# Layer norm ahead of the layers: all sequences' centers, squares and sums first, one root for the last three

### What is the reference?

```python
def _layernorm(x, axis=-1, eps=1e-05):
    m = jnp.mean(x, axis=axis, keepdims=True)
    v = jnp.var(x, axis=axis, keepdims=True)
    return (x - m) / jnp.sqrt(v + eps)

x = x + ga * _L0_attn_ref(h, ...)
h = _layernorm(x, axis=-1) * (1 + cb) + sb
x = x + gb * _L0_ffn_ref(h, ...)          # six layers of attention and feed-forward
```

### What was edited?

Centers, squares and sums of sequences 1, 2 and 3 are put ahead of the rounds. One inverse root over 128x12 elements takes the place of three over 128x4. Inside the rounds stay only the spreading by TensorE, now for all three at round 2, and the scaling by VectorE at rounds 9, 17 and 25, where it was. `inverse_root` is not changed. On ScalarE the squares of sequence 1 come ahead of the shift of unit 0, those of 2 and 3 behind it.

```diff
--- before.py
+++ after.py
@@ -720,9 +720,8 @@
 HALF_AT = (0, 1)
 FFN_AT = {"shift": 80, "center": 83, "square": 84, "sum": 84, "root": 84, "spread": 88, "scale": 89, "gate0": 91, "gate1": 95, "gate2": 96, "gelu": 99,
           "up0": 100, "up1": 101, "up2": 104, "down": 108, "add": 109}
-NORM_ONE = {1: 1, 2: 9, 3: 17}
-NORM_STEP = {"center": 0, "square": 1, "sum": 3, "root": 4, "spread": 7, "scale": 8}
-NORM_STEPS = 9
+NORM_SPREAD, NORM_SCALE = 2, {1: 9, 2: 17, 3: 25}
+NORM_ENDS = (0, B - 1)
 TABLES = (2, 3, 0, 1)
 UNIT_STEPS = 110
 SPLIT_AT = {2: 13, 3: 31, 0: 39, 1: 40, 4: 56, 5: 59}
@@ -732,7 +731,7 @@
 def rounds():
 
     for r in range(UNIT * (UNITS_TF - 1) + UNIT_STEPS):
-        now = [("norm", b, r - first) for b, first in NORM_ONE.items() if 0 <= r - first < NORM_STEPS]
+        now = [("spread", b, 0) for b in NORM_SCALE if r == NORM_SPREAD] + [("scale", b, 0) for b, at in NORM_SCALE.items() if r == at]
         for m in range(UNITS_TF * PARTS):
             s = r - UNIT * (m // PARTS) - PART_FIRST - PART * (m % PARTS)
             if 0 <= s < PART_STEPS:
@@ -1032,64 +1031,75 @@
     c.A.e.activation(t.tab[:, j, :], c.psum[:, 4 + n, :], ACT.Copy).then_inc(*t.tab_kept.by(j))
 
 
-def norm_one_tensor(c, t, b, s):
-
+def norm_center(c, t, b):
+
+    c.PE.e.matmul(c.psum[:, b, :], c.center[:, :], c.xT[:, b, :], start=True, stop=True).then_inc(*t.n_centered.by(b))
+
+
+def norm_squares(c, t, b):
+    A, ps = c.A, c.psum[:, b, :]
+    A.wait_ge(*t.n_centered.on(b))
+    if b >= 2:
+        A.wait_ge(*t.n_summed.on(b - 2))
+    A.e.activation(c.sq4[2 + b % 2][:, :], ps, ACT.Square)
+    A.e.activation(t.z[:, b, :], ps, ACT.Copy).then_inc(*t.n_squared.by(b))
+
+
+def norm_sums(c, t, b):
     PE, ps = c.PE, c.psum[:, b, :]
-    if s == NORM_STEP["center"]:
-        PE.e.matmul(ps, c.center[:, :], c.xT[:, b, :], start=True, stop=True).then_inc(*t.n_centered.by(b))
-    if s == NORM_STEP["sum"]:
-        PE.wait_ge(*t.n_squared.on(b))
-        for k in range(TPB):
-            last = PE.e.matmul(ps[:, k:k + 1], c.sq4[2 + b % 2][:, k * P:(k + 1) * P], c.ones[:, 0:1], start=True, stop=True)
-        last.then_inc(*t.n_summed.by(b))
-    if s == NORM_STEP["spread"]:
-        PE.wait_ge(*t.n_rooted.on(b))
-        for k in range(TPB):
-            last = PE.e.matmul(ps[:, k * P:(k + 1) * P], c.rstd[:, b, k:k + 1].to_broadcast([P, P]), c.ident[:, :], start=True, stop=True)
-        last.then_inc(*t.n_spread.by(b))
-
-
-def norm_one_scalar(c, t, b, s):
-    A, ps = c.A, c.psum[:, b, :]
-    if s == NORM_STEP["square"]:
-        A.wait_ge(*t.n_centered.on(b))
-        if b >= 2:
-            A.wait_ge(*t.n_summed.on(b - 2))
-        A.e.activation(c.sq4[2 + b % 2][:, :], ps, ACT.Square)
-        A.e.activation(t.z[:, b, :], ps, ACT.Copy).then_inc(*t.n_squared.by(b))
-
-
-def norm_one_vector(c, t, b, s):
-    V, ps = c.V, c.psum[:, b, :]
-    if s == NORM_STEP["root"]:
-        V.wait_ge(*t.n_summed.on(b))
-        V.e.tensor_scalar(c.var[:, b, :], ps[:, 0:TPB], 1.0 / P, LN_EPS, ALU.mult, ALU.add).then_inc(*c.v_own.up())
-        inverse_root(c, c.rstd[:, b, :], c.var[:, b, :], c.root_t[:, 0:TPB], t.n_rooted.by(b))
-    if s == NORM_STEP["scale"]:
-        V.wait_ge(*t.n_spread.on(b))
-        V.e.tensor_tensor(t.z[:, b, :], t.z[:, b, :], ps, ALU.mult).then_inc(*t.n_scaled.by(b))
-        V.wait_ge(*t.n_scaled.on(b))
-        V.e.tensor_scalar(t.z[:, b, :], t.z[:, b, :], c.modT[:, 0, 4, b:b + 1], c.modT[:, 0, 3, b:b + 1], ALU.mult, ALU.add).then_inc(*t.normed.by(b))
+    PE.wait_ge(*t.n_squared.on(b))
+    for k in range(TPB):
+        last = PE.e.matmul(ps[:, k:k + 1], c.sq4[2 + b % 2][:, k * P:(k + 1) * P], c.ones[:, 0:1], start=True, stop=True)
+    last.then_inc(*t.n_summed.by(b))
+
+
+def norm_root(c, t, first, last):
+
+    V = c.V
+    flat = lambda x: x[:, first:last + 1, :].rearrange("p b k -> p (b k)")
+    V.wait_ge(*t.n_summed.on(last))
+    V.e.tensor_scalar(c.var[:, first:last + 1, :], c.psum[:, first:last + 1, 0:TPB], 1.0 / P, LN_EPS, ALU.mult, ALU.add).then_inc(*c.v_own.up())
+    inverse_root(c, flat(c.rstd), flat(c.var), c.root_t[:, first * TPB:(last + 1) * TPB], t.n_rooted.by(last))
+
+
+def norm_spread(c, t, b):
+    PE, ps = c.PE, c.psum[:, b, :]
+    PE.wait_ge(*t.n_rooted.on(0 if b == 0 else B - 1))
+    for k in range(TPB):
+        last = PE.e.matmul(ps[:, k * P:(k + 1) * P], c.rstd[:, b, k:k + 1].to_broadcast([P, P]), c.ident[:, :], start=True, stop=True)
+    last.then_inc(*t.n_spread.by(b))
+
+
+def norm_scale(c, t, b):
+    V = c.V
+    V.wait_ge(*t.n_spread.on(b))
+    V.e.tensor_tensor(t.z[:, b, :], t.z[:, b, :], c.psum[:, b, :], ALU.mult).then_inc(*t.n_scaled.by(b))
+    V.wait_ge(*t.n_scaled.on(b))
+    V.e.tensor_scalar(t.z[:, b, :], t.z[:, b, :], c.modT[:, 0, 4, b:b + 1], c.modT[:, 0, 3, b:b + 1], ALU.mult, ALU.add).then_inc(*t.normed.by(b))
 
 
 def transformer_tensor(c, t):
     PE, psum = c.PE, c.psum
-    norm_one_tensor(c, t, 0, NORM_STEP["center"])
+    norm_center(c, t, 0)
     table_tensor(c, t, 0)
-    norm_one_tensor(c, t, 0, NORM_STEP["sum"])
+    norm_sums(c, t, 0)
     for n in range(1, len(TABLES)):
         table_tensor(c, t, n)
-    norm_one_tensor(c, t, 0, NORM_STEP["spread"])
+    norm_spread(c, t, 0)
+    for b in range(1, B):
+        norm_center(c, t, b)
+    for b in range(1, B):
+        norm_sums(c, t, b)
     PE.wait_ge(*t.once.all())
     PE.wait_ge(*t.prepared.on(0))
     PE.wait_ge(*t.tab_kept.all())
     for now in rounds():
         for kind, n, s in now:
-            if kind == "norm":
-                norm_one_tensor(c, t, n, s)
+            if kind == "spread":
+                norm_spread(c, t, n)
             elif kind == "part":
                 part_tensor(c, t, n, s)
-            else:
+            elif kind == "unit":
                 unit_tensor(c, t, n, s)
 
 
@@ -1234,19 +1244,20 @@
 
 def transformer_scalar(c, t):
     A, psum = c.A, c.psum
-    norm_one_scalar(c, t, 0, NORM_STEP["square"])
+    norm_squares(c, t, 0)
     for n in range(len(TABLES)):
         table_scalar(c, t, n)
+    norm_squares(c, t, 1)
     A.wait_ge(*t.zeroed.on(0))
     A.wait_ge(*t.normed.on(0))
     shift_scalar(c, t, 0)
+    for b in range(2, B):
+        norm_squares(c, t, b)
     for now in rounds():
         for kind, n, s in now:
-            if kind == "norm":
-                norm_one_scalar(c, t, n, s)
-            elif kind == "part":
+            if kind == "part":
                 part_scalar(c, t, n, s)
-            else:
+            elif kind == "unit":
                 unit_scalar(c, t, n, s)
 
 
@@ -1373,15 +1384,16 @@
 
 def transformer_vector(c, t):
     V, own = c.V, c.v_own
-    for s in range(NORM_STEPS):
-        norm_one_vector(c, t, 0, s)
+    norm_root(c, t, 0, 0)
+    norm_scale(c, t, 0)
+    norm_root(c, t, 1, B - 1)
     for now in rounds():
         for kind, n, s in now:
-            if kind == "norm":
-                norm_one_vector(c, t, n, s)
+            if kind == "scale":
+                norm_scale(c, t, n)
             elif kind == "part":
                 part_vector(c, t, n, s)
-            else:
+            elif kind == "unit":
                 unit_vector(c, t, n, s)
```

More of the change, by code:

```diff
@@ L828, in transformer_setup @@
     t.split_low, t.zeroed = per("split_low", layers[1:], SPLIT_AT), one("zeroed", [0])
-    t.n_centered, t.n_squared, t.n_summed, t.n_rooted, t.n_spread, t.n_scaled, t.normed = (
-        one("norm_" + n, range(B)) for n in ("centered", "squared", "summed", "rooted", "spread", "scaled", "done"))
+    t.n_centered, t.n_squared, t.n_summed, t.n_spread, t.n_scaled, t.normed = (one("norm_" + n, range(B)) for n in ("centered", "squared", "summed", "spread", "scaled", "done"))
+    t.n_rooted = one("norm_rooted", NORM_ENDS)
     t.ring, t.ring_users = {}, []
```

### What does the profiler show before the change?

The page is one execution under the profiler, slowest core; times in us unless marked ns, Lnnn a source line. Parts: engine busy times, 40 slices in busy tenths (PEclk is TensorE's granted clock), DMA queues, the critical chain, the costliest instruction groups (busy, mean ns, idle before and its releaser), DMA issues.

```text
span 2555.2 us, 121984 instructions
## 1 busy us (share of the span) xinstructions
PE 2367.3 (93%) x53661; PEld 1739.5 (68%) x53661; DVE 1749.7 (68%) x3521; ACT 1600.4 (63%) x5055; POOL 1477.4 (58%) x1452
## 2 busy tenths in 40 slices
PE   9858999999999999999999999999889999999855
PEld 8736777777777777777777777777546666666654
DVE  4497887888878888888888877887345555555422
ACT  3226777777777777777777777777534454454322
POOL 1156676666766676667766676664137665566144
PEclk9979999999999999999999999999979999999967
DMA  4013333333333334333343333333132222222255
GB/s 90 14 32 81 80 83 95 91 82 83 94 90 88 85 83 95 93 85 83 93 95 80 86 91 80 89 85 85 36 78 51 47 47 47 48 47 47 69 193 166
DMA packets 234111, 203.55 MB, mean 80 GB/s; under 512 B 133720, under 2 KB 160230, under 8 KB 233454
## 3 DMA queue, kind: packets, MB, share of 16 engines
q1 hardware_dynamic: 227070, 181.28, 29.2%
q0 software_dynamic: 4336, 14.16, 1.7%
q10 hardware_dynamic: 2176, 0.33, 0.1%
HBM read 84.09 MB, written 16.15 MB: 39 GB/s over the span
## 4 chain that ended last, share of the span: by engine, by line
PE 68%; DVE 16%; issue 5%; POOL 3%; SPq 3%; DMA 3%; ACT 2%; POOLq 0%; ACTq 0%; DVEq 0%
PE psum L1197 8%; PE psum L1215 5%; PE psum L1223 5%; PE psum L1899 5%; PE psum L1098 5%; PE psum L1878 4%; PE psum L1884 3%; PE psum L1100 3%; PE psum L1099 3%; PE psum L1931 3%; DVE kT L1430 3%; PE psum L1921 3%; DVE rotated L1405 3%; PE psum L1174 2%; PE psum L1205 2%
## 5 line engine op out<-in xcount | busy, mean ns | idle before, releaser
L1342 ACT ACTIVATE p<-p,stat 128x64 f32<-128x64 f32 x1536 | 512.3, 336 | 38.2 <-DVE stat L1477 36.2
L1560 POOL TENSOR_TENSOR p<-p,inverse 128x512 f32<-128x512 f32 x192 | 200.3, 1043 | 461.6 <-DVE inverse L1480 460.4
L1197 PE MATMUL psum<-kT,qT 32*32 32x64 f32 x24576 | 305.5, 223 | 27.3 <-issue 25.9
L1197 PEld LDWEIGHTS psum<-kT,qT 32*32 32x32 f32 x24576 | 263.5, 103 | 78.1 <-issue 76.8
L2028 DVE TENSOR_REDUCE largest<-psum 128x1 f32<-128x512 f32 x256 | 164.9, 686 | 221.5 <-PE psum L1884 221.5
L1405 DVE SCALAR_TENSOR_TENSOR rotated<-psum,scales,rotary 128x512 f32<-128x512 f32 x384 | 271.5, 742 | 26.3 <-ACT sq L1278 26.0
L1342 ACT ACTIVATION_READ_ACCUMULATOR p<-p,stat 128x1 f32 x1536 | 289.1, 188 | 0.0
L1539 POOL TENSOR_TENSOR sq<-sq 128x512 f32<-128x512 f32 x192 | 245.3, 1277 | 46.6 <-ACT sq L1278 46.5
L1278 ACT ACTIVATE sq<-psum 128x512 f32<-128x512 f32 x384 | 213.0, 582 | 68.6 <-PE psum L1128 52.3
L1952 ACT ACTIVATE w_by_key<-psum 128x512 f32<-128x512 f32 x128 | 76.5, 597 | 245.0 <-PE psum L1899 245.0
L1215 PEld LDWEIGHTS psum<-pT,v_win 64*64 64x64 f32 x12288 | 197.0, 135 | 48.0 <-issue 40.7
(11 more groups left out here) (344 smaller groups left out, 5488.2 us busy)
## 6 DMA issues: line engine op xcount, KB each, us to landing
v_win<-v_tok SPq DMA_DIRECT2D x576, 128.0 KB
rnorm_wide<-rnorms SPq DMA_DIRECT2D x384, 64.0 KB
v_win<-v_tok SPq DMA_DIRECT2D x336, 64.0 KB
q_rows<-q_rows_all SPq DMA_DIRECT2D x32, 512.0 KB, 4.7
wqkv<-L_ffn_Wqkv SPq DMA_DIRECT2D x96, 64.0 KB, 2.4
rel_values<-sq SPq DMA_DIRECT2D x60, 64.0 KB, 2.2
wo<-L_ffn_Wo SPq DMA_DIRECT2D x48, 64.0 KB
wqkv<-L_ffn_Wqkv SPq DMA_DIRECT2D x12, 256.0 KB, 2.9
```

The source lines that it names most:

```text
L1197: last = PE.e.matmul(psum[WIN * blk:WIN * (blk + 1), f, out], q[rows, g, half, tok:tok + WIN], k[rows, g, half, tok:tok + 2 * WIN], start= ...
L1342: last = A.e.activation(p, p, ACT.Exp, bias=t.stat[:, h, 2 * g + f:2 * g + f + 1], accum_out=t.sum[:, h, g, f:f + 1])
L1560: G.e.tensor_tensor(p, p, t.inv[:, h, :, :].unsqueeze(3).to_broadcast([P, GROUPS_TF, 2, 2 * WIN]), ALU.mult).then_inc(*t.p_scaled.by(m))
```

### What were the times without the change?

| | before |
|---|---|
| median of three runs | 2559.96 us (2552.66 to 2569.27) |
| the profiled execution | 2556.95 us, span 2555.2 us |
| TensorE busy | 2367.3 us, 93% |
| VectorE busy | 1749.7 us, 68% |
| ScalarE busy | 1600.4 us, 63% |
| GpSimd busy | 1477.4 us, 58% |
| mean granted clock of TensorE | 0.963 |

### What was predicted before the run?

VectorE was taken to set the pace while the first unit is built, busy 36.57 of 40 us. Root chains of 16.9 us, less 7.9 of waits and 1.0 ahead, gain 8.0 us: 2552 us, range 2541 to 2563.

### Did it help?

The edit hardly moved the run time (-0.35%).

| | before | after |
|---|---|---|
| median of 18 runs each | 2561.56 us | 2552.57 us |
| range of those runs | 2552.18 to 2569.27 | 2543.08 to 2562.91 |
| the profiled execution | 2556.95 us | 2555.83 us |
| VectorE busy in the span | 1749.7 us | 1737.3 us |
| TensorE busy in the span | 2367.3 us | 2373.5 us |

The ratio of after to before is 0.9965, 95% interval 0.9951 to 0.998: 9.0 us less by the medians, 5 to 13 us less by the interval. The two profiled executions differ by 1.1 us only; single runs of one kernel spread over some 17 to 20 us, so the gain can't be read from that pair's ends. Where the change acts the traces do repeat to a few tenths, and there it can be read.

A forecast was written before the change was run, and what follows sets the result against it.

The forecast's parts named there:

- The size of a step: First unit's rounds: three root chains take 16.9 us out of VectorE's queue, 7.9 us return as idle, 9.0 us remain.
- Each chain hides such a wait: At each root chain, the next rotation also waits for GpSimd's second add, ending 2.6 us after the rotations before it.
- The gain was put down to the roots alone: Inside the rounds, only the three root chains leaving VectorE's queue were counted as gain: 9.0 us after hidden waits.
- The price ahead of the first unit: Ahead of the first unit, the added work mostly fits in idle time and costs 1.0 us.
- The term for the squares: Ahead of the first unit, the square of sequence 1 precedes the shift GpSimd and TensorE wait for: some 0.5 us.
- the one for the root: Ahead of the first unit, the sums and the root may push the first rotation by another 0.5 us.
- The lead is carried on: Behind the first unit's stretch no work changes, so the net gain of 8.0 us should be kept.
- The feared case: First rotation pushed to 126 us, TensorE sets the pace where units overlap; 3 us lost, kernel takes 2563 us.

### Why was the prediction right, and where two of its steps missed?

**The main cause.** The three inverse roots stood in VectorE's queue in front of rotations while the first unit was built. Two kernels that differ in the roots alone, three of four columns in the rounds or one of twelve ahead of them, reached the second unit 70.78 and 62.82 us after VectorE's gated add, the last thing ahead of the norm: 7.96 us for the roots. The times say the same. With roots and spreads back in the rounds, and centers, squares and sums left ahead of them, the kernel took 2553.85 us beside 2554.61 for the kernel before, a ratio of 0.9997 (0.9987 to 1.0008), where the whole change has 0.9965 (0.9951 to 0.998). With nothing moved, but the nine Newton operations left out of each of the three roots, the ratio was 0.9965 (0.995 to 0.9979) as well.

A lead is counted here from that gated add to GpSimd's first operation for a later unit, in one trace of each kernel, against the kernel before. At the second unit it is 8.45 us for the whole change.

**The size of a step.** It was forecast that of 5.6 us of each chain 2.6 us are no gain, since GpSimd's adds end that much after the rotations and the next rotation needs them: 9.0 us for three. (Three times 2.6 is 7.8 and not the 7.9 that was taken off, which changes nothing.) In the traces the lead grows in three steps, one at each place where a root stood, of 3.09, 3.40 and 2.91 us, 9.40 in all. The sum was right within 0.4 us, but not every part of it:

- *"Each chain hides such a wait" of 2.6 us* holds, but not as the whole account at the first chain. Between the two kernels that differ in the roots alone the steps are 2.85, 2.77 and 2.77 us, 8.39 in all, as the wait that is left is 2.7 us each time. VectorE and GpSimd set the pace there in turn: in the kernel after, the rotation of the fourth piece waits 1.53 us for GpSimd's add. In the whole change the second piece begins 3.82 us after the end of the first piece's rotations, because TensorE does all three spreads in between (4.54 us in one go), ahead of the projection that the piece needs. With each spread in the round before its scaling, 2.69 us were measured. The forecast left out where the spreads were put: 1.13 us lost. Part of that is the clock: over those 4.54 us the mean granted clock was 0.62 of full speed, and a single spread takes 2.08 us at 1.2 GHz (in the kernel before) and 1.05 at 2.4 GHz (where it stands in the round before its scaling).
- *The gain was put down to the roots alone.* The center and the squares of a sequence also stood inside a piece: its four rotations took 4.1 us in the kernel before and 2.7 without them. With roots and spreads back in the rounds this part makes the three steps 2.16 us larger and gives a lead of 1.95 us at the second unit; the forecast had it at nothing. The two misses, 1.13 us lost and 2.16 gained, have opposite signs and in part cancelled: 8.39 - 1.13 + 2.16 = 9.42, beside the 9.40 measured.

The two parts are not quite separate. In the kernel before TensorE stands idle for 4.09 us during the first root, and the spread and the center behind it then take 2.08 and 2.01 us, at granted clocks of 0.50 and 0.55 (0.50 is 1.2 GHz); in the third piece VectorE waits 0.48 us between its rotations. With the Newton operations left out TensorE is idle for 1.31 us there, the same two take 1.16 and 1.12 us at 1.00 (2.4 GHz), and the 0.48 us are gone, though no center was moved.

**The price ahead of the first unit.** Forecast 1.0 us, half for the square of sequence 1 before the shift and half for sums and root. Measured: the first rotation is 0.95 us later. With centers, squares and sums ahead of the rounds, but not the root, it is 0.21 us later than in the kernel before, so that is what they cost. With the root ahead as well and the spreads in the rounds before their scalings it is 0.62 us later, so the root costs 0.41. The other 0.33 us are the same sums of sequences 2 and 3, for which TensorE took 2.37 us in the profiled execution of the whole change, at a mean granted clock of 0.82, and 2.03 in those two, at 1.00. The term for the squares was too large, the one for the root about right, and the clock was not in it. That the root costs so little hangs on its being one: three roots in the same place cost the first rotation another 3.63 us, and the lead at the second unit falls from 8.45 to 4.87 us.

**The lead is carried on.** Net forecast 8.0 us; 8.45 us at the second unit in the traces, 9.0 us by the medians of 18 runs each. That the forecast 2552 us and the measured 2552.57 agree to a microsecond is luck: the interval of the gain is 5 to 13 us, and the median before was 2559.96 us in its first three runs and 2561.56 in 18. The feared case, in which TensorE sets the pace where units overlap and the lead is waited off, did not come: the interval of the ratio leaves no room for it, though from one trace it could not have been told. The lead at the start of each later unit drifts from execution to execution: between the two profiled runs it is 8.45 us at the second unit, 6.89 at the third, 8.03 at the eleventh and 1.73 at the last, while for the kernel with the shortened roots it is 9.08, 7.26, 5.77 and 10.34. How much of the fall between the second and the third unit is real, as all the changed kernels show some of it (0.8 to 1.8 us), stays open.

**How a small operation becomes a long one.** A root over four columns is one variance and eleven operations of 0.16 to 0.17 us, 2.3 us when nothing holds it. Inside the rounds three operations of each root took 1.18 to 1.29 us, and each of these ended when an operation of GpSimd did. The kernel before, VectorE and GpSimd:

```profile
127.50 1.29 DVE L211 TENSOR_SCALAR root_t<-var 128x4 int32<-128x4 int32 x1
128.83 1.19 DVE L213 TENSOR_SCALAR rstd<-root_t 128x4 int32<-128x4 int32 x1
130.05 1.18 DVE L221 TENSOR_TENSOR root_t<-rstd 128x4 f32<-128x4 f32 x1
131.26 0.16 DVE L223 SCALAR_TENSOR_TENSOR root_t<-root_t,var 128x4 f32<-128x4 f32 x1
...
127.48 1.28 POOL L1545 TENSOR_TENSOR kT<-kT,rotated 128x512 f32<-128x512 f32 x1
...
129.95 1.25 POOL L1539 TENSOR_TENSOR sq<-sq 128x512 f32<-128x512 f32 x1
```

GpSimd's first add ends at 128.76 and the shift at 128.79; the sum of squares ends at 131.20 and the third operation at 131.23. The Trainium skill, "SBUF — State Buffer", section "Who interferes with whom", says that VectorE and GpSimd share a pair of ports, and that where VectorE needs it, with two inputs in SBUF or in a mode that uses both of its ports, the one that comes second "fully blocks" for the whole of the other's instruction. These rows agree: an operation of 0.16 or 0.17 us that comes behind a GpSimd operation ends 0.03 us after it. The root gets through one operation for each one of GpSimd's here, so it lasts as long as GpSimd's three and then needs its own rest. In the kernel after, the one root begins at 122.16 us, after GpSimd's split has ended (121.16), and meets none. That place is part of the gain: of three roots put there one by one, the first began beside the split and took 3.8 us.

### What carries over to other kernels?

A chain of small dependent operations on VectorE costs most where it stands beside GpSimd's work and in front of what the next stage waits for; look for a stretch in which VectorE idles and GpSimd is silent, and put it there once, over all columns, since an operation on twelve columns took 0.17 us here and one on four 0.16. Count as gained only what the next wait doesn't hide: three chains of 16.7 us gave 8.4 where nothing but the roots was changed. When work is gathered in one place, look on each engine at what then stands behind it: three spreads in a row took 1.1 us of the gain back.

### What did the runs show of the hardware that was not expected?

An operation on 128x12 elements took 0.17 us, one on 128x4 0.16 us, so the merged root takes 2.35 us to the start of what follows, against 2.25 for one over four columns when undisturbed (the second of three roots ahead of the rounds). The Trainium skill, "VectorE: DVE Perf Modes", section on the TRN2 errata, says that VectorE's operations on operands in SBUF carry a fixed extra cost per instruction; the two widths here agree with that.

Where a small operation waits for GpSimd, the kind of operation did not matter much in these traces: the integer shift (1.29 us), the product of a tile with itself (1.18) and the fused product of two tiles (1.11) were all held.
